# Ring counts read between the row loads, sums loaded in 512 KB pieces, residual rows multiplied ahead of the loads

**Trace summary.** The page is one execution under the profiler, slowest core; times in us unless marked ns, Lnnn a source line. Parts: engine busy times, 40 slices in busy tenths (PEclk is TensorE's granted clock), DMA queues, the critical chain, the costliest instruction groups (busy, mean ns, idle before and its releaser), DMA issues.

```text
span 307.0 us, 9856 instructions
## 1 busy us (share of the span) xinstructions
PE 282.3 (92%) x2925; PEld 231.9 (76%) x2925; DVE 268.5 (87%) x946; ACT 216.6 (71%) x674; POOL 201.4 (66%) x230
## 2 busy tenths in 40 slices
PE   2779999999999999969879999999999999999873
PEld 2356776666666677635679999999999999999821
DVE  7688999999999999995779999988988888999771
ACT  2547888888888887543556887887888788788701
POOL 6877777555555556667747666766757877667640
PEclk9999999999999999997999999999999999999999
DMA  3576766566565311223763532223333233320797
GB/s 88 187 288 223 223 218 200 187 196 213 197 220 197 111 58 58 62 62 97 232 220 82 127 101 75 66 66 87 101 81 85 68 94 91 90 71 7 234 357 232
DMA packets 33924, 43.38 MB, mean 141 GB/s; under 512 B 6546, under 2 KB 27299, under 8 KB 31953
## 3 DMA queue, kind: packets, MB, share of 16 engines
q1 hardware_dynamic: 23552, 14.25, 17.4%
q10 hardware_dynamic: 4032, 15.73, 14.9%
q0 software_dynamic: 6288, 12.78, 13.0%
HBM read 27.87 MB, written 14.78 MB: 139 GB/s over the span
## 4 chain that ended last, share of the span: by engine, by line
PE 49%; DVE 26%; issue 10%; DMA 5%; SPq 4%; POOL 3%; ACT 1%; DVEq 1%; ACTq 0%; POOLq 0%
PE bank L1499 9%; PE sc_all L1479 9%; PE sc_all L1483 9%; DVE work L890 4%; DVE st L847 3%; POOL expert_rows L537 3%; DMA wgu_sb<-expert_rows 3%; SPq L419 2%; PE bank L1463 2%; PE sc_all L1265 2%; DVE work L861 2%; PE bank L1313 2%; PE sc_all L1519 2%; DVE aog L910 2%; PE sc_all L1246 2%
## 5 line engine op out<-in xcount | busy, mean ns | idle before, releaser
L537 POOL DMA_INDIRECT expert_rows<-work x95 | 96.8, 1019 | 43.9 <-issue 30.0
L496 POOL DMA_INDIRECT dispatched_rows<-rr,slot x64 | 63.9, 998 | 39.2 <-DVE slot L996 22.2
L1193 DVE SCALAR_TENSOR_TENSOR work<-sc_all,wcur,work 128x128 f32<-128x128 f32 x190 | 57.9, 346 | 14.8 <-PE sc_all L1483 9.6
L729 ACT ACTIVATE work<-sc_all,wcur 128x128 f32<-128x128 f32 x190 | 59.3, 363 | 3.7 <-PE sc_all L1479 1.6
L1499 PE MATMUL bank<-wd_sb,work 128*128 x380 | 58.6, 277 | 2.7 <-DVE work L1193 2.6
L1479 PE MATMUL sc_all<-work,wcur 128*128 128x128 f32 x380 | 58.1, 276 | 0.8 <-DVE wcur L1130 0.8
L1483 PE MATMUL sc_all<-work,wcur 128*128 128x128 f32 x380 | 58.0, 275 | 0.0
L736 ACT ACTIVATE work<-bank,work 128x128 f32<-128x128 f32 x95 | 34.9, 367 | 29.8 <-PE bank L1499 29.8
L1499 PEld LDWEIGHTS bank<-wd_sb,work 128*128 128x128 f32 x380 | 50.1, 192 | 3.9 <-issue 3.8
L1479 PEld LDWEIGHTS sc_all<-work,wcur 128*128 128x128 f32 x380 | 50.0, 192 | 1.1 <-ACT work L723 1.0
L1130 DVE COPY wcur<-wgu_sb 128x516 f32 x95 | 49.1, 517 | 1.2 <-issue 0.7
(11 more groups left out here) (208 smaller groups left out, 509.4 us busy)
## 6 DMA issues: line engine op xcount, KB each, us to landing
wgu_sb<-wgu ACTq DMA_DIRECT2D x8, 1032.0 KB
work<-dispatched_rows SPq DMA_DIRECT2D x95, 65.0 KB
wd_sb<-wd ACTq DMA_DIRECT2D x4, 1024.0 KB
wgu_sb<-expert_rows SPq DMA_DIRECT2D x16, 256.0 KB
rr<-rr SPq DMA_DIRECT2D x16, 128.0 KB, 2.9
bd_sb<-bd ACTq DMA_DIRECT2D x2, 1024.0 KB
expert_rows<-work POOLq DMA_INDIRECT x95, 2.3
out<-wgu_sb SPq DMA_DIRECT2D x5, 256.0 KB, 5.5
```

What stands on the lines that cost most here:

```text
L496: pool.indirect_dma_start(xs_dram, bass.IndirectOffsetOnAxis(ap=slot[:, u % BUFS, k, s:s + 1], axis=0), rr[:, u % BUFS, k, s, :], None).th ...
L537: pool.indirect_dma_start(y_dram, bass.IndirectOffsetOnAxis(ap=xs[:, r, D + 1:D + 2].bitcast(U32), axis=0), ysb[:, j % Y, :], None, bounds ...
L729: nc.scalar.activation(sg[:, r, q * P:(q + 1) * P], g_ps[r][:, q * P:(q + 1) * P], ACT.Silu, bias=wcur[:, j % WB, 2 * FF + q:2 * FF + q + ...
L1193: V.scalar_tensor_tensor(out=hh[:, r, q * P:(q + 1) * P], in0=u_ps[r][:, q * P:(q + 1) * P], scalar=wcur[:, j % WB, 2 * FF + 2 + q:2 * FF ...
```

**Old kernel.**

| what | value |
| --- | --- |
| median of three runs | 307.53 us (306.7 to 308.03) |
| the profiled execution, its own time | 308.75 us |
| its span in the trace | 307.0 us |
| PE busy | 282.3 us (92%) |
| DVE busy | 268.5 us (87%) |
| ACT busy | 216.6 us (71%) |
| POOL busy | 201.4 us (66%) |
| mean granted TensorE clock | 0.993 |

**Reference program.**

```python
def _L0_ffn_ref(hidden_states, Wgate, bgate, Wg, bg, Wu, bu, Wd, bd):   # E = 32 experts, top K = 2, H = 128, I = 256
    x = hidden_states.reshape(-1, Hs)                                   # 4096 tokens
    probs = jax.nn.softmax(x @ Wgate + bgate, axis=-1)
    router_w, sel = jax.lax.top_k(probs, K)
    comb = (jax.nn.one_hot(sel, E, dtype=x.dtype) * router_w[..., None]).sum(axis=1)
    def body(acc, xs):
        Wg_e, bg_e, Wu_e, bu_e, Wd_e, bd_e, w_e = xs
        h = jax.nn.silu(x @ Wg_e + bg_e) * (x @ Wu_e + bu_e)
        acc = acc + w_e[:, None] * (h @ Wd_e + bd_e)
        return (acc, None)
...
h = _L0_tok_ref(x, L0_tok_W, L0_tok_b)                  # x: 32 x 128 token ids, embedding of width 128
h = h + _L0_attn_ref(_layernorm(h, axis=-1), ...)       # linear attention with decay, 8 heads
h = h + _L0_ffn_ref(_layernorm(h, axis=-1), ...)        # the mixture of experts above
```

**Patch.** Three things. First, the 16 register loads of the ring counts (ring_w) no longer stand in a block behind the last row load: from tile 78 on, one follows each row load. For that VectorE computes ring_w later, in tile 14 instead of tile 5, outside the steps that TensorE awaits for the late tile list (TAB_STEPS 18 becomes 16), and SyncE waits for it before tile 78. Second, the loads of ya and yb go in pieces of CL = 8 sequences instead of 4: 8 DMAs of 512 KB instead of 16 of 256 KB. The chunks of the sums and the stores stay at CB = 4. Third, TensorE does the h2 product of its three chunks first, directly behind the last tile, and waits for the loads only before the products of ya and yb.

```diff
--- before.py
+++ after.py
@@ -200,6 +200,7 @@
         ysb = in_work(R * ROW + XT * P + 4 * FF, Y * D).rearrange("p (a d) -> p a d", a=Y)
 
         CB = 4
+        CL = 8
         ON_PE = (1, 4, 6)
         ON_DVE = [c for c in range(SEQS // CB) if c not in ON_PE]
         ya = wgu_sb[:, 0:SEQS * D].rearrange("p (t d) -> p t d", d=D)
@@ -338,7 +339,7 @@
         pe_sum_ready = sem("pe_sum_ready")
         sum_ready = sem("sum_ready")
         stored = sem("stored")
-        TAB_STEPS = 18
+        TAB_STEPS = 16
         EARLY_STEPS = 12
         CONST_IDENT = 7
         CONST_MASKS = CONST_IDENT + 2
@@ -411,19 +412,23 @@
             sp.wait_ge(tab_ready, 2)
             row = first_row(EARLY)
             rows_complete()
+            real = []
             for j in range(EARLY, TILES):
                 load_rows(j, row)
                 if j + 1 < TILES:
                     row = first_row(j + 1)
-
-            real = [sp.value_load(ring_w[0:1, r:r + 1], min_val=16 * (TOP * TOK // P // R), max_val=16 * uses(0))
-                    for r in range(R)]
+                if j == TILES - 2 - R:
+                    sp.wait_ge(tab_step, TAB_STEPS + 2)
+                if j >= TILES - 1 - R and len(real) < R:
+                    r = len(real)
+                    real.append(sp.value_load(ring_w[0:1, r:r + 1], min_val=16 * (TOP * TOK // P // R), max_val=16 * uses(0)))
+
             for r in range(R):
                 sp.wait_ge(y_out[r], real[r])
-            for c in range(SEQS // CB):
+            for c in range(SEQS // CL):
                 sp.wait_ge(loaded[c], 16 * uses(c))
-                sp.dma_start(ya[:, c * CB:(c + 1) * CB, :], y_t[:, 0, c * CB:(c + 1) * CB, :]).then_inc(loaded[c], 16)
-                sp.dma_start(yb[:, c * CB:(c + 1) * CB, :], y_t[:, 1, c * CB:(c + 1) * CB, :]).then_inc(loaded[c], 16)
+                sp.dma_start(ya[:, c * CL:(c + 1) * CL, :], y_t[:, 0, c * CL:(c + 1) * CL, :]).then_inc(loaded[c], 16)
+                sp.dma_start(yb[:, c * CL:(c + 1) * CL, :], y_t[:, 1, c * CL:(c + 1) * CL, :]).then_inc(loaded[c], 16)
             for i, c in enumerate(ON_DVE):
                 sp.wait_ge(sum_ready, i + 1)
                 sp.dma_start(out_t[:, c * CB:(c + 1) * CB, :], yb[:, c * CB:(c + 1) * CB, :]).then_inc(stored, 16)
@@ -1175,10 +1180,10 @@
                                                      op0=ALU.mult, op1=ALU.add)))
                 step_of(V.tensor_scalar_min(tab[:, 0:1], tab[:, 0:1], float(E - 1)))
                 step_of(V.tensor_scalar_min(tab[:, 1:2], tab[:, 1:2], float(DUMMY)))
+                assert k[0] == TAB_STEPS
 
             def late_lists():
 
-                assert k[0] == TAB_STEPS
                 dve.wait_ge(tab_made, 1)
                 V.tensor_copy(tab_e[:, EARLY + 2:TILES + 2], tab_ps[0:1, 0:TILES - EARLY]).then_inc(tab_ready, 1)
                 V.tensor_copy(tab_b[:, EARLY:TILES], tab_ps[0:1, P:P + TILES - EARLY]).then_inc(tab_ready, 1)
@@ -1217,7 +1222,7 @@
                     late_sums()
                 if j == 4:
                     late_tiles()
-                if j == 5:
+                if j == EARLY + 2:
                     real_tiles()
                 if j == 7:
                     late_lists()
@@ -1226,7 +1231,7 @@
 
             for i, c in enumerate(ON_DVE):
                 q = slice(c * CB, (c + 1) * CB)
-                dve.wait_ge(loaded[c], 16 * uses(c) + 16 * TOP)
+                dve.wait_ge(loaded[c * CB // CL], 16 * uses(c * CB // CL) + 16 * TOP)
                 V.tensor_tensor(ya[:, q, :], ya[:, q, :], h2[:, q, :], ALU.add).then_inc(sum1_ready, 1)
                 dve.wait_ge(sum1_ready, i + 1)
                 V.tensor_tensor(yb[:, q, :], ya[:, q, :], yb[:, q, :], ALU.add).then_inc(sum_ready, 1)
@@ -1514,10 +1519,12 @@
                     late_table()
 
             for i, c in enumerate(ON_PE):
-                pe.wait_ge(loaded[c], 16 * uses(c) + 16 * TOP)
-                for k, src in enumerate((ya, yb, h2)):
-                    ins = M(bank[i][:], ident[:], src[:, c * CB:(c + 1) * CB, :].rearrange("p t d -> p (t d)"),
-                            start=(k == 0), stop=(k == 2))
+                M(bank[i][:], ident[:], h2[:, c * CB:(c + 1) * CB, :].rearrange("p t d -> p (t d)"), start=True, stop=False)
+            for i, c in enumerate(ON_PE):
+                pe.wait_ge(loaded[c * CB // CL], 16 * uses(c * CB // CL) + 16 * TOP)
+                for k, src in enumerate((ya, yb)):
+                    ins = M(bank[i][:], ident[:], src[:, c * CB:(c + 1) * CB, :].rearrange("p t d -> p (t d)"), start=False,
+                            stop=(k == 1))
                 ins.then_inc(pe_sum_made, 1)
```

**After the run.** The edit saved 0.62% of the run time.

| what | before | after |
| --- | --- | --- |
| median | 307.53 us (306.61 to 308.62, 7 runs) | 305.55 us (304.0 to 306.01, 7 runs) |
| ratio after / before | | 0.9938, 95% interval 0.9913 to 0.9962 |
| span of the profiled execution | 307.0 us | 304.3 us |
| PE busy, DVE busy | 282.3 us, 268.5 us | 281.5 us, 267.0 us |

The change makes the kernel 0.6% faster, 2.0 us by the medians. The two traces differ by 2.7 us; 0.4 us of that lies ahead of the end (TensorE leaves the tiles at 291.1 us before and at 290.75 after), and single executions of one kernel differ by more than this. The profiled execution of the kernel before took 308.75 us, more than any of its seven timed runs, so the two traces overstate the gain somewhat.

A forecast was written before the change was run, and what follows sets the result against it. With the sum loads early, TensorE's own work sets the end: 291.1 + 8.4 = 299.5 us instead of 302.1, with 4.9 us behind it unchanged. Gain 2.6 us less friction, 2.3: 305.2 us, between 304.1 and 306.7 in 8 of 10 cases.

The forecast's parts named there:

- The main cause: End of kernel: the sum loads set it; 16 register loads hold SyncE, so the first goes out some 10 us late.
- The start of the loads: SyncE's queue behind the last row load: the sum loads can start near 278 us, about 6.5 us earlier.
- The 4 MB: Sum loads: about 16 us to land from the first issue, in by about 293 us, ahead of their use.
- The reason why not all 5.4 us come back: End of the tiles: TensorE leaves them only at 291.1 us and VectorE at 291.9, so not all is gained.
- VectorE's two moved operations: Ring counts on VectorE: the move is only two tiny operations in another tile.
- TensorE's work: Sums behind the tiles: two chunks took 5.6 us, so three take 8.4, ending at 299.5 us instead of 302.1.
- The tail: Copy, store and end behind TensorE's last product: the 4.9 us stay.
- The way in which it could have been slower: Early loads during ten full tiles stretch each last tile by 0.4 us: about 309 us; slower given 0.07.

**Why the prediction was right, and where a term of it was wrong.**

The prediction was 305.2 us (304.1 to 306.7), faster; measured were 305.55 us and a ratio of 0.9938 (0.9913 to 0.9962).

**The main cause.** The time fell because the loads of the sums go out earlier: SyncE no longer reads 16 ring counts in a block behind its last row load, and the first load of the sums is issued at 279.1 us instead of 284.55. With this part alone the kernel took 304.98 us, ratio 0.9946 (0.9925 to 0.9968) to the kernel before timed beside it (306.93 us), as good as the whole change; with the loads late again and the rest of the change kept (512 KB pieces, h2 products first, the ring counts computed later on VectorE) it took 305.99 us, ratio 0.9974 (0.9957 to 0.9991); and the whole change with 256 KB pieces had 304.68 us and 0.9939. Once the loads are early, neither the size of the pieces nor the order of the products matters: SyncE was ready 11.6 to 12.1 us after TensorE left the tiles in all three kernels with early loads.

**The start of the loads: right, 1 us early.** It was put near 278 us, because the DMA engines moved only 2 GB/s between 278 and 280; it was 279.1. SyncE was free at 276.2 and then waited 2.9 us for the results of the last real tile: the low rate did not yet mean that the last of them had landed. This cost nothing. The 4 MB were forecast to be in by about 293 (278 plus the 16 us taken for them is 294) and were in by about 291.6: the DMA engines' busy share was 0.64 from 291 to 292 us and 0.09 in the next microsecond. Issued late, the same loads were spread over 16 us, from 284.55 to the last chunk at 300.66. Two things made them slower there: the stores of the first chunks (from 293.4 us on) ran among the last loads, and the pieces were half as large; early loads took about 13.7 us in pieces of 256 KB and 12.5 in pieces of 512 KB. The Trainium skill, page "DMA: Bandwidth & Descriptors", section "Issuing engines are not separate DMA queues", says that DMAs of all issuing engines run on the same 16 DMA engines and interleave. This trace agrees: with the sum loads and the stores of SyncE and ScalarE in flight together, from 293 to 301 us before, the DMA engines moved 344 to 384 GB/s, no more than the early loads alone (up to 402).

**The reason why not all 5.4 us come back: right.** The engines leave the tiles only at 291 us, and their own work follows.

**VectorE's two moved operations: put at nothing, worth 0.2 us by the traces.** With the ring counts computed in tile 14 instead of tile 5, GpSimd's result writes of tiles 12 and 14 start 2.69 us apart instead of 2.90. All six kernels with the new order show the small number and both with the old one the large.

**TensorE's work: oversized by 0.7 us.** It was scaled to 3/2 of the 5.6 us between the start of the two last chunks and their end, 8.4 us. That stretch held a wait for a load, seen at the weight load of the second of these chunks in the kernel before:

```profile
299.24 0.30 PEld L1519 LDWEIGHTS sc_all<-wgu_sb,ident 128*128 128x128 f32 x2 [0.73 <-DMA wgu_sb<-expert_rows]
```

Without waits 18 passes took 7.75 us (290.75 to 298.5), 0.43 us each. The end of the products was forecast at 299.5 and came at 298.5 (0.4 us of this lies in the earlier end of the tiles).

**The tail: this step failed.** The 4.9 us from the last product to the end were taken over unchanged; they were 5.8 us. The tail was read as one chain of copy, store and close. There is a second chain, which the chain of waits did not show: GpSimd's closing drain, the instruction with which it ends, of 12 us, beginning at 292 us with the writes of the last padding tiles. Before, it ended 2.0 us ahead of SyncE and was hidden; with the loads early SyncE was ready at 302.8 us and waited for the drain until 304.1. With four padding writes left out, so that the drain starts at 286.6 us and ends at 296.4, the changed kernel took 303.42 us, ratio 0.9885 (0.9864 to 0.9905) to the kernel before, and its tail was 4.5 us (297.1 to 301.6). The same omission in the kernel before gave 0.9997 (0.9980 to 1.0014). So the drain takes back 1.6 us by the ratios (0.9938 less 0.9885, of 307 us), with intervals that leave 0.2 to 3 us; the two tails say 1.3 us. The tails of all the traces divide in the same way: 4.5 to 4.9 us in the four kernels in which SyncE is last, 5.8 in the three with early loads, all the writes and the full sums.

The two errors, 1.0 us too late at the products and 0.9 us too short behind them, nearly cancel. The number came out well for a reason that was partly luck.

**The bound behind it.** With half of the sums' arithmetic left out (h2 not added) the changed kernel took 305.53 us, no less than the whole change. Measured from TensorE's leaving the tiles, SyncE was ready after 10.9 us instead of 12.0, although the products took 2.6 us less: the stores, at 250 to 290 GB/s, filled the DMA engines for 7 us. And the end did not move at all, because of the drain. Halving the sums' arithmetic is worth nothing here while the drain stays.

**The way in which it could have been slower** was that loads under ten full tiles stretch the tiles. They did not: with the loads running, from 280 to 288 us, TensorE's tiles still followed each other every 1.45 us.

**Not settled:** how the 0.26% that the rest of the change brings with late loads divides between the pieces, the products and the 0.2 us of VectorE's order, and what GpSimd's drain waits for.

**What to carry to other kernels.**

When register loads stand in a block between two DMAs of a queue, put them in the waits that the queue has anyway; here 16 loads held the queue for 9 us. When something at the end of a program is made shorter, list when each engine finishes, its closing drain included, before taking the tail over as a constant: an engine with nothing left to compute can still be the last. Price a repeated operation from a stretch in which nothing waits. Measure the end of a kernel from the last point at which two traces do the same work; the stages ahead of it moved by more than a microsecond from one execution to the next.

**What the runs showed of the hardware.**

GpSimd's closing drain is long: 11.9 us from 292.2 us in the kernel after, 12.2 us in the kernel before, 9.8 us in the changed kernel where the last four of its indirect writes were left out. It begins near the end of the writes, and the profile may place the last of them behind its start (in the kernel after the drain begins at 292.2 us, the last two writes at 292.37 and 294.13). What is steady is where it ends: 8.9 to 9.0 us after the end of GpSimd's last write in the six kernels with all writes (295.15 and 304.1 us in the kernel after), 8.6 and 9.7 us in the two with four writes left out. The drains of two other engines end with their last work: TensorE's at 293.7 + 4.85 = 298.5 us, where its last product ends, and VectorE's at 297.6 + 0.73 = 298.3, where its last addition ends. What GpSimd's waits for in these 9 us no row shows. The landing of its last write is not all of it: where half of the sums' arithmetic was left out, SyncE's wait for the result writes (L436) was followed by a wait of 1.6 us for the stores (L437), which ended at 301.6 us. So the last write had landed by 300.0 us, 4.6 us before the drain's end.

```profile
SPq L436 <- DMA expert_rows<-work: 2.9, 1, 2.9
SPq L437 <- DMA out<-wgu_sb: 1.6, 1, 1.6
```

The Trainium skill, page "VectorE: DVE Perf Modes", section "The DRAIN you can't avoid", says of the drains that the runtime adds in front of and behind every kernel that they are constant, about 12 ns, on all five engines. The drains here belong to a line of the kernel itself (L59), so it is open whether they are the ones meant. SyncE's 7 ns is of that order; GpSimd's 11,865 ns, TensorE's 4,852 and VectorE's 728 are not, and the measurement decides.

The stores of the output, 256 KB each, ran at 281 to 292 GB/s with the DMA engines full (297 to 302 us in the kernel after). The loads of the sums ran at 373 to 402 GB/s in pieces of 512 KB (282 to 291 us in the kernel after), and in pieces of 256 KB, the only difference, at 314 to 349 GB/s from 280 to 288 us and 377 to 386 behind that.
